# The last 1x1 mix: one image column in each row half of the array, by all 192 output channels

## What was changed

Each image column now has 64 slots (`mix_all`, 49 used, the rest zero), so that a transposed pair has one column on partitions 0 to 48 and the other on 64 to 112. Each of the two is multiplied on its own by all 192 channels of the weights, which are held twice, without zeros between. A unit is four image columns by 192 channels in two PSUM banks; there are 32 units, in three pairs of banks. Transposes are interleaved with the units, ScalarE makes all copies, and all additions come before the statistics of the next image. `READY` becomes 32 units for each quarter. To make room, `boxed` lies in `hop`, and its margins are cleared in every image.

```diff
-        mix = sb("mix", [128, W, C1 + 1])
+        mix_all = sb("mix_all", [128, W, 64])
+        mix = mix_all[:, :, 0:C1 + 1]
-        boxed = sb("boxed", [128, NBOX, H + 2])
+        boxed = hop[:].rearrange("p a b -> p (a b)")[:, 0:NBOX * (H + 2)].rearrange("p (j h) -> p j h", j=NBOX)
-        FINAL = [(c, C // 3, 8) for c in range(0, C, C // 3)]
-        FINAL_UNITS = [(c, m, w, v) for c, m, w in FINAL for v in range(W // (2 * w))]
-        NF = len(FINAL_UNITS)
-        READY = (8, 16, 24, 24)
-        FINAL_BANK = (4, 6, 0, 2)
+        SLOTS, HALVES = 2, 1
+        FINAL_W = 2 * SLOTS
+        NX = W // FINAL_W
+        NF = NX * HALVES
+        FC = C // HALVES
+        READY = tuple(NX * (1 + q * HALVES // Q) for q in range(Q))
+        FINAL_BANK = (4, 6, 2)
@@ tensor
-                for t in range(16):
-                    if t >= 4:
-                        pe.wait_ge(S["t_turned_act" if t % 2 == 0 else "t_turned_dve"], n * 8 + t // 2 - 1)
+                def turn_out(t):
+                    if t >= 2:
+                        pe.wait_ge(S["t_turned_act"], n * 16 + t - 1)
                     for i in range(4):
                         j = 4 * t + i
-                        last = turn(ps[0:T, t % 4, i * 128:(i + 1) * 128], mix[:, 2 * j:2 * j + 2, :], ident)
+                        last = turn(ps[:, t % 2, i * 128:(i + 1) * 128], mix_all[:, 2 * j:2 * j + 2, :], ident)
                     last.then_inc(S["t_turned"], 1)
-                for u, (c, m, w, v) in enumerate(FINAL_UNITS):
-                    if u < 4:
-                        for name in ("t_turned_act", "t_turned_dve"):
-                            pe.wait_ge(S[name], n * 8 + (u + 1 if u < 2 else u + 5))
-                    if u >= 4:
-                        pe.wait_ge(S["final_out"], n * NF + u - 3)
-                    for bank in range(2):
-                        o = ps[:, FINAL_BANK[u % 4] + bank, 0:w * m].rearrange("p (c w) -> p c w", w=w)
-                        for i in range(w // 2):
-                            last = mm(o[:, :, 2 * i:2 * i + 2], turned[0:T, (2 * v + bank) * (w // 2) + i, :],
-                                      blk_o[0:T, c:c + m, :], start=i == 0, stop=True, skip_group_check=True)
+                def final(u):
+                    half, x = divmod(u, NX)
+                    pe.wait_ge(S["t_turned_act"], n * 16 + SLOTS * x // 4 + 1)
+                    if u >= 3:
+                        pe.wait_ge(S["final_out"], n * NF + u - 2)
+                    for slot in range(SLOTS):
+                        for side in range(2):
+                            o = ps[:, FINAL_BANK[u % 3] + side, 0:SLOTS * FC].rearrange("p (c s) -> p c s", s=SLOTS)
+                            last = mm(o[:, :, slot], turned[64 * side:64 * side + C1 + 1, SLOTS * x + slot, :],
+                                      blk_o[64 * side:64 * side + C1 + 1, half * FC:(half + 1) * FC],
+                                      start=slot == 0, stop=True, skip_group_check=True)
                     last.then_inc(S["final"], 1)
+                turn_out(0)
+                turn_out(1)
+                for u in range(NF):
+                    final(u)
+                    if u < NX and SLOTS * (u + 1) % 4 == 0 and SLOTS * (u + 1) // 4 + 1 < 16:
+                        turn_out(SLOTS * (u + 1) // 4 + 1)
@@ scalar
-                for t in range(0, 16, 2):
+                for t in range(16):
                     act.wait_ge(S["t_turned"], n * 16 + t + 1)
-                    nc.scalar.copy(work_r[0:T, t // 4, 512 * (t % 4):512 * (t % 4) + 512], ps[0:T, t % 4, :])\
+                    nc.scalar.copy(work_r[:, t // 4, 512 * (t % 4):512 * (t % 4) + 512], ps[:, t % 2, :])\
                         .then_inc(S["t_turned_act"], 1)
@@ vector
                 def box_out(t):
                     m = min(4, NBOX - 4 * t)
+                    if t == 0:
+                        dve.wait_ge(S["plane_2"], (n + 1) * 2 * PAIRS)
+                        v.memset(boxed[:, :, 0:LO + 1], 0.0)
+                        v.memset(boxed[:, :, LO + BOX + 1:H + 2], 0.0)
-                for t in range(1, 16, 2):
-                    dve.wait_ge(S["t_turned"], n * 16 + t + 1)
-                    v.tensor_copy(work_r[0:T, t // 4, 512 * (t % 4):512 * (t % 4) + 512], ps[0:T, t % 4, :])\
-                        .then_inc(S["t_turned_dve"], 1)
-                for u, (c, m, w, i) in enumerate(FINAL_UNITS):
+                for u in range(NF):
+                    half, x = divmod(u, NX)
                     dve.wait_ge(S["final"], n * NF + u + 1)
-                    y = image[:, c:c + m, 2 * w * i:2 * w * (i + 1)].rearrange("p c (b w) -> p b c w", b=2)
-                    o = ps[:, FINAL_BANK[u % 4]:FINAL_BANK[u % 4] + 2, 0:w * m].rearrange("p b (c w) -> p b c w", w=w)
+                    y = image[:, half * FC:(half + 1) * FC, FINAL_W * x:FINAL_W * (x + 1)]\
+                        .rearrange("p c (s b) -> p c b s", b=2)
+                    o = ps[:, FINAL_BANK[u % 3]:FINAL_BANK[u % 3] + 2, 0:SLOTS * FC].rearrange("p b (c s) -> p c b s", s=SLOTS)
                     v.tensor_tensor(y, y, o, ALU.add).then_inc(S["final_out"], 1)
-                    if more and NF - GQ - 2 <= u < NF - 2:
-                        x_stats(n + 1, 0, u - (NF - GQ - 2))
-                    if more and u == NF - 2:
-                        x_aggregate(0)
+                if more:
+                    for g in range(GQ):
+                        x_stats(n + 1, 0, g)
+                    x_aggregate(0)
```

More of the change, by code:

```diff
@@ L21 @@
 NBOX = BOX // WO
-T = 2 * (C1 + 1)
+T = 128
 EPS = 1e-5
@@ L97, in constant_tables @@
     tab["edge"] = edge
-    lane12 = np.zeros((128, 2 * CG))
-    lane12[[C1, 2 * C1 + 1]] = np.tile(np.eye(2), (1, CG))
+    lane12 = np.zeros((128, CG))
+    lane12[[C1, 64 + C1]] = 1
     tab["lane12"] = lane12
     keep = np.ones((128, 1))
-    keep[[C1, 2 * C1 + 1]] = 0
+    keep[[C1, 64 + C1]] = 0
     tab["keep"] = keep
@@ L119, in constant_tables @@
     spread = np.zeros((128, 128))
-    spread[:C1, :T] = np.kron(np.ones((1, 2)), np.eye(C1, C1 + 1))
+    spread[:C1] = np.kron(np.ones((1, 2)), np.eye(C1, 64))
     once["spread2"] = spread
-    lane2 = np.zeros((128, 2))
-    lane2[:T] = np.kron(np.eye(2), np.ones((C1 + 1, 1)))
-    once["lane2"] = lane2
     at, packed = {}, []
@@ L181, in build @@
         blk_c = sb("blk_c", [128, C0 * WB])
-        blk_o = sb("blk_o", [128, C, 2])
+        blk_o = sb("blk_o", [128, C])
         bias_s = sb("bias_s", [128, C0])
@@ L206, in build @@
         mrep = hop[0:HALF, 0, 0:2 * 128].rearrange("p (s h) -> p s h", s=2)
-        const_o = hop[:, 1, 0:2 * C].rearrange("p (c w) -> p c w", w=2)
+        const_o = hop[:, 1, 0:C]
         yparts = sb("yparts", [128, GQ, 12])
@@ L255, in build @@
             "back_1", "back_1_out", "back_2", "back_squares", "back_copied",
-            "abs_sum", "abs_done", "t_turned", "t_turned_act", "t_turned_dve", "final", "final_out", "link")}
+            "abs_sum", "abs_done", "t_turned", "t_turned_act", "final", "final_out", "link")}
         loaded = [[sem(f"loaded{q}_{i}") for i in range(LOADS)] for q in range(Q)]
@@ L603, in _ @@
                 pe.wait_ge(S["abs_done"], n + 1)
-                for t in range(16):
-                    if t >= 4:
-                        pe.wait_ge(S["t_turned_act" if t % 2 == 0 else "t_turned_dve"], n * 8 + t // 2 - 1)
+                turned = work_r[:].rearrange("p a (b h) -> p (a b) h", h=128)
+                def turn_out(t):
+                    if t >= 2:
+                        pe.wait_ge(S["t_turned_act"], n * 16 + t - 1)
                     for i in range(4):
                         j = 4 * t + i
-                        last = turn(ps[0:T, t % 4, i * 128:(i + 1) * 128], mix[:, 2 * j:2 * j + 2, :], ident)
+                        last = turn(ps[:, t % 2, i * 128:(i + 1) * 128], mix_all[:, 2 * j:2 * j + 2, :], ident)
@@ L610, in _ @@
                     last.then_inc(S["t_turned"], 1)
-                turned = work_r[:].rearrange("p a (b h) -> p (a b) h", h=128)
-                for u, (c, m, w, v) in enumerate(FINAL_UNITS):
-                    if u < 4:
-                        for name in ("t_turned_act", "t_turned_dve"):
-                            pe.wait_ge(S[name], n * 8 + (u + 1 if u < 2 else u + 5))
-                    if u >= 4:
-                        pe.wait_ge(S["final_out"], n * NF + u - 3)
-                    for bank in range(2):
-                        o = ps[:, FINAL_BANK[u % 4] + bank, 0:w * m].rearrange("p (c w) -> p c w", w=w)
-                        for i in range(w // 2):
-                            last = mm(o[:, :, 2 * i:2 * i + 2], turned[0:T, (2 * v + bank) * (w // 2) + i, :],
-                                      blk_o[0:T, c:c + m, :], start=i == 0, stop=True, skip_group_check=True)
-                    last.then_inc(S["final"], 1)
+                def final(u):
[9 more added lines that the diff above has]
```

(15 more changed lines are left out.)

## What the kernel has to compute

```python
x = x + _L0_conv_ref(_gn(x), L0_conv_w, L0_conv_b)        # group norm, one 3x3 for every channel
# layer 1, on _gn(x): 48 channels, of them 16 pass, 16 through a fractional and 16 through a plain Fourier domain
x_0o = _c1x1(x_0, conv_0_w, conv_0_b)
return _c1x1(jnp.concatenate([x_0o, ifrft, x_1o], axis=1), conv2_w)   # 48 -> 192
x = x + _L1_conv_ref(_gn(x), ...)
```

## The kernel as it stood

| | |
|---|---|
| median of 3 runs | 6828.49 us (6824.15 to 6828.5) |
| the profiled execution: span | 6821.4 us |
| TensorE products, busy | 6257.9 us (92%) |
| VectorE busy | 4050.0 us (59%) |
| ScalarE busy | 1967.7 us (29%) |
| hardware DMA queue, share of 16 engines | 22.1%, 404.29 MB |
| mean granted TensorE clock | 0.951 |

### Profiler output for the unedited kernel

How to read it: one execution, slowest core, us unless ns; L and a number is a source line. 1 busy time by engine, 2 the same in 40 slices (tenths; PEclk the granted TensorE clock), 3 DMA queues, 4 the chain that set the end, 5 groups by cost and what they waited for, 6 DMA issues and landing times.

```text
span 6821.4 us, 102617 instructions
## 1 busy us (share of the span) xinstructions
PE 6257.9 (92%) x37270; PEld 5255.6 (77%) x37270; DVE 4050.0 (59%) x7491; ACT 1967.7 (29%) x3120; POOL 778.8 (11%) x613
## 2 busy tenths in 40 slices
PE   7899898998989989899898998989989899898997
PEld 4877868778687886878868788687886878768787
DVE  6555575556755457564665656656456565565754
ACT  1321413224132241321323223232232422324222
POOL 0100202002020020200202002020020200202001
PEclk9999999999999999999999999999999999999998
DMA  3050050500405014050140501305023050220502
GB/s 84 1 149 1 9 141 1 149 1 19 131 1 149 1 29 121 1 149 1 41 109 1 149 1 52 98 1 149 1 62 87 1 149 1 72 78 1 149 1 75
DMA packets 796889, 411.69 MB, mean 60 GB/s; under 512 B 9568, under 2 KB 796080, under 8 KB 796208
## 3 DMA queue, kind: packets, MB, share of 16 engines
q1 hardware_dynamic: 796336, 404.29, 22.1%
HBM read 202.93 MB, written 201.33 MB: 59 GB/s over the span
## 4 chain that ended last, share of the span: by engine, by line
issue 88%; POOL 9%; PE 2%; POOLq 0%; DVE 0%; ACT 0%; DVEq 0%; ACTq 0%
POOL work_r L771 1%; POOL work_r L767 1%; POOL work_r L775 1%; POOL work_r L785 1%; POOL mix L817 1%; POOL work_f L785 1%; POOL work_f L775 1%; POOL work_f L767 1%; PE ps L621 1%; POOL work_r L779 1%; POOL work_f L779 1%; POOL work_f L771 1%; PE ps L563 0%; PE ps L564 0%; PE ps L579 0%
## 5 line engine op out<-in xcount | busy, mean ns | idle before, releaser
L429 PE MATMUL ps<-w1s,work_r 96*128 96x48 f32 x8192 | 975.7, 273 | 0.0
L429 PEld LDWEIGHTS ps<-w1s,work_r 96*128 96x128 f32 x8192 | 966.1, 194 | 0.0
L396 PE MATMUL ps<-image,band 128*128 128x384 f32 x2048 | 858.2, 501 | 5.9 <-ACT image L630 5.9
L397 PE MATMUL ps<-image,band 128*128 128x381 f32 x2048 | 835.2, 490 | 0.0
L398 PE MATMUL ps<-image,band 128*128 128x381 f32 x2048 | 831.9, 488 | 0.0
L992 DVE COPY work_r<-ps 96x512 f32<-96x512 f32 x512 | 349.9, 686 | 779.7 <-PE ps L439 777.7
L951 DVE SCALAR_TENSOR_TENSOR image<-ps,rstd,image 128x768 f32<-128x768 f32 x512 | 517.0, 1010 | 470.9 <-PE ps L398 470.9
L621 PE MATMUL ps<-blk_o,work_r 98*128 98x128 f32 x6144 | 713.1, 278 | 17.8 <-DVE image L1157 17.8
L621 PEld LDWEIGHTS ps<-blk_o,work_r 98*128 98x128 f32 x6144 | 698.8, 193 | 30.7 <-DVE image L1157 30.7
L630 ACT ACTIVATE image<-image,nmean 128x768 f32<-128x768 f32 x512 | 431.3, 922 | 895.9 <-DVE dev L930 769.7
L767 POOL TENSOR_TENSOR work_r<-work_r 128x512 f32<-128x512 f32 x64 | 80.5, 1258 | 5112.3 <-ACT work_r L675 5112.3
(11 more groups left out here) (201 smaller groups left out, 8464.1 us busy)
## 6 DMA issues: line engine op xcount, KB each, us to landing
image<-x SPq DMA_DIRECT2D x256, 768.0 KB, 9.0
out<-image SPq DMA_DIRECT2D x256, 768.0 KB, 7.8
table<-tables SPq DMA_DIRECT2D x1, 1098.0 KB, 5.1
work_r<-once SPq DMA_DIRECT2D x1, 334.0 KB, 5.3
w1t_sb<-w_t SPq DMA_DIRECT2D x1, 36.0 KB, 4.3
work_r<-w_t SPq DMA_DIRECT2D x1, 36.0 KB, 2.0
wraw<-l_w SPq DMA_DIRECT2D x1, 4.5 KB, 5.1
wraw<-l_b SPq DMA_DIRECT2D x1, 0.5 KB, 4.8
```

What stands on the lines that cost most here:

```text
L396: mm(o, band[:, 1, :], image[:, c, :], start=True, stop=False)
L397: mm(o[:, :, 1:W], band[:, 0, :], image[:, c, 0:W - 1], start=False, stop=False)
L429: last = mm(o, work_r[0:HALF, b % 4, (4 * half + i) * 128:(4 * half + i + 1) * 128], w1s[:, half, :], start=half == 0, stop=half == 1)
```

## Forecast, written ahead of the run

The chain of last mix, first quarter's store and load, statistics and convolution was taken to bound each image's end; 36 us on 15 boundaries and 10 us of clears led to 6875 us, range 6800 to 7125.

## On the chip

Change in run time: +1.5%.

The changed kernel takes 6931.61 us (6930.7 to 6932.64, 4 runs) against 6827.32 us before in the same comparison: ratio 1.0154, interval 1.0139 to 1.0168. It is 104 us slower; the prediction had 48 us. The profiled executions have spans of 6821.4 and 6928.9 us.

A forecast was written before the change was run, and what follows sets the result against it.

The forecast's parts named there:

- What bounds the stage: Image's end: last mix, first quarter's store and load, statistics, next convolution form a chain; freed TensorE time falls into the transfer wait.
- The mix's end: Last mix of an image: 1.0 us a unit with handoffs, 32 units, ending near 3397.5.
- The chain behind the store: From mix's end to next convolution: start at 3428.2 instead of 3425.77, 2.4 us on 15 boundaries, 36 us.
- store to first statistics: Image boundary: 17.2 us pass from the first quarter's store to the next image's first statistics.
- statistics: Next image's first quarter on VectorE: eight pairs take 8.2 us.
- aggregation: After the eight pairs of statistics at the image boundary: 0.8 us.
- to the mean (the loop's jump): After the aggregation at the image boundary: 2.8 us go to the loop.
- mean to convolution: Last term of the boundary chain: 1.7 us to the start of the next convolution.
- The clears: Two clears of the shared buffer on VectorE in each image: perhaps 0.6 us an image, 10 us.
- Row halves that run one after the other: Slow case in the mix: 1.57 us a unit, 20 us a boundary, 7148 us; no chance of its own.
- slower strided additions: VectorE's additions in the mix: a slow case lying between the forecast and 7148 us; no chance of its own.

## Afterwards

### Why the prediction was right in direction and too small

**Main cause.** The change released the first quarter's store only when the whole last mix had ended, 35.3 us after the first transpose instead of 22.9, and put the next image's statistics behind all additions. The next convolution waits for this chain, not for TensorE. The store left 12.3 us later; behind it the chain shortened from 39.7 to 33.4 us, as the statistics no longer alternate with additions; 6.0 us a boundary remain. Shown from both sides: the kernel before with the late release and the statistics' new place alone took 7186.8 us (360 us more), and the changed kernel with the first store released at 22.7 us (the addition to that quarter left out) took 6734.1 us, 198 us less than the 6931.6 us of the change.

**What bounds the stage: right.** The prediction said that the chain of store, load, statistics and convolution sets the boundary, and that TensorE's savings fall into the wait for the transfer. TensorE lost 272.6 us of busy time, and VectorE's wait for the loaded data grew from 73 to 280 us.

**The mix's end: nearly right, in part by luck.** I took 1.0 us a unit and an end 34.6 us after the first transpose; measured were 1.045 us and 35.09 us. The halves run together: pairs of instructions start 6 to 7 ns apart, 0.162 us from pair to pair, where one 192-column instruction alone would take 0.16 us, an estimate from the 384-column products of the convolution (0.64 us for two instructions). The Trainium skill (TensorEngine Tiling, Key Properties) has different tiles running in parallel; the trace agrees. The prediction's sum was 0.90 us, to which 0.1 us was added for handoffs, from no row. In the start times the pairs and transposes at their usual steps make 0.87 us of a unit; the other 0.17 us are longer steps at the changes between transposes and half-array products (0.34 us for two units), which the sum did not have.

**The chain behind the store: the step that failed.** I summed 30.7 us from the mix's end to the convolution; it is 33.6. The table compares the terms:

| term, us | predicted | measured (mean) |
|---|---|---|
| mix's end, from the first transpose | 34.6 | 35.09 |
| store issued after it | 0 | 0.17 |
| store to first statistics | 17.2 | 16.36 |
| statistics | 8.2 | 9.89 |
| aggregation | 0.8 | 0.75 |
| to the mean (the loop's jump) | 2.8 | 4.70 |
| mean to convolution | 1.7 | 1.73 |
| convolution, from the first transpose | 65.3 | 68.69 |

The two large misses, 1.7 us for the statistics and 1.9 us for the way to the mean, have one origin: I took durations from places where something else ran at the same time. The store-to-statistics term, 0.8 us shorter than taken, hid a part of them by luck. Two rows of VectorE in the kernel before, at the boundary that was read, show what ran in between: the second pair of statistics, which starts 2.06 us after the first (3403.02), and the last addition, which follows the aggregation (3419.56).

```profile
3405.08 1.01 DVE L906 BATCH_NORM_STATS2 parts<-image 128x6 f32<-128x384 f32 x2
...
3420.07 1.17 DVE L1157 TENSOR_TENSOR image<-image,ps 128x1024 f32<-128x1024 f32 x1
```

The 2.8 us of the jump were counted from the end of that addition, but the aggregation had ended 1.1 us earlier (57.27 against 58.36 us), so the interval that fits the new order was 3.65 us in the kernel before. In the new one it is 4.70 us (means of 15 boundaries, the last of them without a jump). The trace has the branch itself: in the kernel before VectorE's sequencer, which issues its instructions, reached it 1.5 us before the aggregation's end and needed 5.2 us to the next pass; in the changed kernel 0.6 us before, and 5.5 us. So less of the jump lies under work, and the two differences make up the 1.05 us between the intervals. That it is the jump is shown: with the statistics moved behind the jump, 0.69 us remained and the kernel took 6883.8 us, 48 us less.

The statistics I took at their own speed, 1.02 us a pair; in the changed kernel each two pairs (1.94 us) wait for the next transfer, 2.7 us apart. Before, VectorE showed no such wait, as the statistics alternated with additions, 2.05 us from one to the next; but the four loads of the quarter landed 2.7, 2.7 and 2.4 us apart there too, so the term could have been had from the landings. With the old mix and the new order alone, the two terms came out at 9.91 and 4.80 us: they belong to the order, not to the row halves.

Since the start before was 62.65 us on the mean, not the 62.87 of the one boundary read, a boundary costs 6.04 us instead of 2.4: 91 us instead of 36.

**The clears: right.** I estimated 0.6 us an image for the two clears of the shared buffer; they take two times 0.31 us, and the stage holding them grew by 0.6 us, from 33.1 to 33.7.

**Left out: the end of the last image.** Its stores also start later, and it takes 6.1 us more.

**The rivals.** Row halves that run one after the other (1.57 us a unit) did not come, nor did slower strided additions: 0.95 us for 768 elements, against the scaled 0.92. The clock does not explain the loss. The mean granted clock fell from 0.951 to 0.922, but the mix ran at 1.00; at the boundary shown 0.54 (0.5 is the lower level, 1.2 GHz) was granted in the 33.9 us between the store and the convolution, in which TensorE was busy for 1.2 us. The first convolution products run slow after that boundary in both kernels, and alike (1.65, 1.48, 1.48, 1.49, 1.19, then 0.80 us), and the whole convolution took 127.8 us there in both; on the mean of 15 images it fell from 127.4 to 126.6 us.

### What to carry to other kernels

Before crediting a faster stage, find the event inside it that releases the next stage's transfer. If a new loop order makes every output finish at the end, that event moves there, and a stage that ends 23 us earlier may still start the next one 6 us later. No run here combines the row halves with an early store in a complete kernel; what that would take is open. When a wait or a jump is taken from a trace to be reused in another order, count it from the work that will precede it there, not from what happened to end last in the old order; and when work stands closer behind a transfer than before, look at how far apart its pieces land.

### What was not expected of the hardware

- The jump back of VectorE's loop costs 4.3 us in the chain, with 4.99 us from aggregation to the mean on the 14 boundaries that have it, against 0.69 us where the jump had passed under the wait. On the last image, which stands outside the loop, the interval is 0.69 us too. From the branch's record to the first of the next pass it is 5.5 us in the changed kernel, 5.2 us in the kernel before, and 3.0 us with the statistics moved behind the jump, where it comes right after the mix. At one boundary 344 GB/s were moved during the jump of the changed kernel and 54 GB/s during that of the other; that the transfers slow the jump is not shown.
- Products on different row halves overlap even when they are not neighbours in the program: with both products of a unit on one half ahead of those on the other, instructions still started in pairs, 13 to 14 ns apart, and 16 of them took 1.68 us instead of 1.57. That the two of a pair are of different halves is read from this pace, as the records do not name the half.
- At a change between whole-array transposes and half-array products the steps are longer each way: 0.20 us from the last transpose to the first pair, 0.27 us from the first pair to the second and 0.26 us from the last pair to the next transpose, 0.165 us from there to the second transpose, where 0.112 us is the usual step of transposes and 0.162 us of pairs. That is 0.34 us per two units, about 5 us an image. The Trainium skill (TensorEngine Tiling, Key Properties) has a change of tiling mode draining the engine. The trace agrees in that the longer steps stand at these changes; no run here separates a drain from another cause.
